# One pass of 512 columns for the first batch tile, and pair weights as one broadcast row

**Trace summary.** How to read it: one execution, slowest core, us unless ns; L and a number is a source line. 1 busy time by engine, 2 the same in 40 slices (tenths; PEclk the granted TensorE clock), 3 DMA queues, 4 the chain that set the end, 5 groups by cost and what they waited for, 6 DMA issues and landing times. The chain is left out here.

```text
span 498.4 us, 7278 instructions
## 1 busy us (share of the span) xinstructions
PE 485.6 (97%) x2328; PEld 407.2 (82%) x2328; DVE 347.4 (70%) x589; ACT 167.5 (34%) x291; POOL 154.9 (31%) x121
## 2 busy tenths in 40 slices
PE   8899699999999999999999999999999999999996
PEld 8899688888888888888887888888888888888883
DVE  3996489789957996689976944752685564642576
ACT  4542263424111311253233212422423472342321
POOL 3950199974444434477980000000000000000000
PEclk9999799999999999999999999999999999999999
DMA  9999443940292009622791075059004000000000
GB/s 229 325 222 236 133 128 99 224 100 1 53 236 51 0 18 251 151 75 74 171 245 28 2 212 126 0 113 221 3 6 163 16 1 1 0 0 0 1 1 2
DMA packets 30643, 48.81 MB, mean 98 GB/s; under 512 B 2928, under 2 KB 9108, under 8 KB 30616
## 3 DMA queue, kind: packets, MB, share of 16 engines
q1 hardware_dynamic: 17816, 27.50, 21.3%
q10 hardware_dynamic: 12800, 20.97, 18.8%
HBM read 48.46 MB, written 0.01 MB: 97 GB/s over the span
## 5 line engine op out<-in xcount | busy, mean ns | idle before, releaser
L488 PE MATMUL ps<-x_hl,w_hl 128*128 128x512 f32 (+1 forms) x576 | 213.3, 370 | 6.3 <-DVE x_hl L651 5.4
L490 PE MATMUL ps<-x_hl,w_hl 128*128 128x512 f32 (+1 forms) x576 | 212.4, 369 | 0.0
L489 PE MATMUL ps<-x_hl,w_hl 128*128 128x512 f32 (+1 forms) x576 | 211.6, 367 | 0.0
L488 PEld LDWEIGHTS ps<-x_hl,w_hl 128*128 128x128 f32 x576 | 109.7, 191 | 25.1 <-issue 5.1
L490 PEld LDWEIGHTS ps<-x_hl,w_hl 128*128 128x128 f32 x576 | 109.7, 191 | 18.2
L489 PEld LDWEIGHTS ps<-x_hl,w_hl 128*128 128x128 f32 x576 | 109.8, 191 | 18.1
L366 ACT CAST x_hl<-xT 128x512 fp32r<-128x512 f32 (+1 forms) x96 | 56.1, 585 | 155.3 <-PE ps L490 80.1
L651 DVE TENSOR_TENSOR x_hl<-xT,x_hl 128x512 fp32r<-128x512 f32 (+1 forms) x96 | 67.7, 706 | 50.2 <-ACT x_hl L366 49.3
L325 POOL TENSOR_TENSOR w_hl<-h,w_hl 128x512 fp32r<-128x512 f32 x48 | 69.9, 1466 | 37.7 <-ACT w_hl L360 35.4
L651 DVE TENSOR_TENSOR x_hl<-h,x_hl 128x512 fp32r<-128x512 f32 (+1 forms) x48 | 39.5, 827 | 27.5 <-ACT x_hl L366 26.4
L640 DVE STREAM_TRANSPOSE xT<-x_raw 128x512 f32<-128x512 f32 x80 | 52.8, 690 | 7.1 <-DMA x_raw<-in_r_x_dram 7.0
(11 more groups left out here) (91 smaller groups left out, 344.1 us busy)
## 6 DMA issues: line engine op xcount, KB each, us to landing
x_raw<-in_r_x_dram ACTq DMA_DIRECT2D x16, 1024.0 KB, 16.1
h<-in_L_rec_W_dram SPq DMA_DIRECT2D x48, 256.0 KB, 7.1
x_raw<-in_r_x_dram SPq DMA_DIRECT2D x8, 1024.0 KB, 10.1
x_raw<-in_r_x_dram ACTq DMA_DIRECT2D x4, 512.0 KB, 8.9
x_raw<-in_r_x_dram SPq DMA_DIRECT2D x4, 512.0 KB, 10.2
x_raw<-in_L_rec_W_dram SPq DMA_DIRECT2D x1, 2048.0 KB, 9.1
x_raw<-in_r_x_dram ACTq DMA_DIRECT2D x8, 128.0 KB, 7.1
x_raw<-in_r_x_dram SPq DMA_DIRECT2D x8, 128.0 KB, 8.8
```

The costliest lines, as they stand in the source:

```text
L488: pe.matmul(acc, w_hi_ap, x_hi_ap, start=start, stop=False)
L489: pe.matmul(acc, w_hi_ap, x_lo_ap, start=False, stop=False)
L490: return pe.matmul(acc, w_lo_ap, x_hi_ap, start=False, stop=stop)
```

**Timings so far.**

- time, median of 3 (lowest to highest): 498.15 us (496.71 to 498.76)
- profiled execution, its time / its span: 500.21 us / 498.4 us
- TensorE busy: 485.6 us, 97%
- VectorE / ScalarE / GpSimd busy: 70% / 34% / 31%
- granted TensorE clock, mean: 0.993
- first matmul of the first batch tile starts at: 8.46 us
- idle before the first of the three matmuls (line 488), whole kernel: 6.3 us, 5.4 of it for VectorE
- one turn of a 128x512 k-tile / its low part on VectorE: 690 ns / 706 ns
- low part of one 128x512 k-tile of W1 on GpSimd: 1466 ns
- moved by DMA in the first 10 us: 202 GB/s

**Task.**

```python
# x: (2048, 32, 64), W1: (2048, 1024), W2: (1024, 512), W3: (512, 64), Wc: (64 + 496, 1), all float32
gram = jnp.einsum('bnd,bmd->bnm', x, x)
pairs = gram[:, _IU, _JU]                     # the 496 pairs i < j
flat = x.reshape(x.shape[0], -1)
h = _batchnorm(jax.nn.relu(flat @ W1 + b1), g1, beta1)
h = _batchnorm(jax.nn.relu(h @ W2 + b2), g2, beta2)
hof = h @ W3 + b3
inter = jnp.concatenate([hof, pairs], axis=1)
return inter @ Wc + bc
```

**Change tried.** The first batch tile becomes one visit of 512 columns, and all later visit numbers fall by one. Its k-tiles come in four parts of four, each 1 MB of x in four loads. The pair weights are loaded as one row of 496 broadcast to all partitions; GpSimd multiplies each row of pairs by a mask of the partitions it belongs to, into 32 rows of 32, and VectorE sums these into the same `c_raw` as before. These 31 steps stand behind k-tile 11 of GpSimd's low parts. The constants are transposed by TensorE behind k-tile 13 of the first tile, C behind k-tile 12. The stage for W1 behind the first tile holds 8 k-tiles. SyncE takes half of the loads of the later x, ScalarE the other half.

```diff
-W_STAGE = 4
+W_STAGE = 8
 PROD = 2
 BLKS = NT // 32
 HB = NT // 2
-HALVES = (slice(0, BLKS // 2), slice(BLKS // 2, BLKS))
-V_B = TILES + 1
+V_B = TILES
 V_END = V_B + TILES
 LAG = HL_SLOTS
 WARM_UP = 22
-WC_EARLY = 20
-C_AT = KT - 6
-X_PART2_AT = 6
-PARTS = ((0, 4), (4, 8), (8, KT))
+NC = NF * (NF - 1) // 2
+NC = NF * (NF - 1) // 2
+C_AT = KT - 5
+PAR_AT = KT - 3
+FILL_AT = KT - 5
+PARTS = tuple((k, k + 4) for k in range(0, KT, 4))
+X_SP = {0: 0, 2: 1, 5: 2, 8: 3}
+X_ACT = {1: 1, 3: 2, 6: 3}
+X1_AT = KT - 6
...
+        row_is = sb("row_is", [P, NF])
+        wc_pairs = sum_in[:, 0, 0:NC]
+        c_rows_of = row(setup[:, 2:TILES, :]).rearrange("p (i j) -> p i j", j=NF)
...
-            load_w1(0, 0)
-            load_part(sp, 0, 0, (0, 1))
-            load_w1(0, 1)
-            load_part(sp, 0, 1, (0, 1))
-            for k in range(2, X_PART2_AT):
+            for k in range(KT):
                 load_w1(0, k)
-            load_part(sp, 0, 2, (0, 1))
-            for k in range(X_PART2_AT, KT):
-                load_w1(0, k)
-            for part in range(len(PARTS)):
-                load_part(sp, 1, part, (0, 1))
+                if k in X_SP:
+                    load_part(sp, X_SP[k], (0, 1))
+                if k == KT // 2:
+                    sp.dma_start(wc_pairs, Wc[HO:HO + NC, :].rearrange("a o -> o a").to_broadcast([P, NC])
+                                 ).then_inc(c_loaded, 16)
...
-            sp.wait_ge(pool_set, 1)
-            for i in range(WC_EARLY):
-                load_wc(i)
-            reload_x(sp, 1, 1, (0, 1), x_first, HALVES[0])
-            for k in range(W_STAGE):
+            sp.wait_ge(w_hi, TILES)
+            load_w1(1, 0)
+            load_w1(1, 1)
+            reload_x(sp, 1, 1, (0, 1))
+            load_w1(1, 2)
+            load_w1(1, 3)
+
+            sp.wait_ge(c_split, 2)
+            for k in range(TILES, KT):
                 load_w1(1, k)
-            for i in range(WC_EARLY, NF - 1):
-                load_wc(i)
-            reload_x(sp, 2, 1, (0, 1), x_loaded, HALVES[1])
-
-            sp.wait_ge(c_split, 2)
-            for k in range(W_STAGE, KT):
-                load_w1(1, k)
-            reload_x(sp, TILES, TILES - 1, (0, 1))
+            with sp.Fori(2, TILES) as n:
+                reload_x(sp, n, n, (0, 1))
...
+            pool.affine_select(out=row_is[:, :], in_=ones[:, 0:NF], compare_op=ALU.is_ge, fill=0.0, base=0,
+                               pattern=[[-DK, NF]], channel_multiplier=1).then_inc(pool_set, 1)
+            pool.wait_ge(pool_set, 5)
+            pool.affine_select(out=row_is[:, :], in_=row_is[:, :], compare_op=ALU.is_ge, fill=0.0, base=DK - 1,
+                               pattern=[[DK, NF]], channel_multiplier=-1).then_inc(pool_set, 1)
+            pool.memset(row(setup[:, 2:TILES, :]), 0.0).then_inc(pool_set, 1)
+
+            def fill_c():
+
+                pool.wait_ge(pool_set, 7)
+                pool.wait_ge(c_loaded, 16)
+                at = 0
+                for i in range(NF - 1):
+                    n = NF - 1 - i
+                    pool.tensor_scalar(c_rows_of[:, i, i + 1:NF], wc_pairs[:, at:at + n], row_is[:, i:i + 1], None,
+                                       ALU.mult).then_inc(c_rows, 1)
+                    at += n
...
             for k in range(KT):
                 lo_of_w1(0, k)
+                if k == FILL_AT:
+                    fill_c()
...
-                if k == 1:
-                    load_part(act, 0, 2, (2, 3))
-                if X_PART2_AT <= k < X_PART2_AT + len(PARTS):
-                    load_part(act, 1, k - X_PART2_AT, (2, 3))
-                hi_of_x(0, k, True, slice(0, HB), first=True)
-            reload_x(act, 1, 1, (2, 3), x_first, HALVES[0])
-            for k in range(KT):
-                hi_of_x(1, k, True, slice(HB, NT))
-                if k == KT // 2:
-                    reload_x(act, 2, 1, (2, 3), x_loaded, HALVES[1])
+                if k in X_ACT:
+                    load_part(act, X_ACT[k], (2, 3))
+                hi_of_x(0, k, True, first=True)
+                if k == X1_AT:
+                    reload_x(act, 1, 1, (2, 3))
...
+                    if turn_constants and k == PAR_AT:
+                        pe.wait_ge(pool_set, 4)
+                        pe.wait_ge(par_loaded, 96)
+                        pe.transpose(ps_par, par_rows, ident[0:NPAR, 0:NPAR]).then_inc(par_turned, 1)
+                    if turn_constants and k == C_AT + 1:
                         pe.wait_ge(c_built, 1)
                         pe.transpose(ps_c, c_full[:, :, :].rearrange("p j e -> p (j e)"), ident).then_inc(c_turned, 1)
...
-            tile1(0, cols=slice(0, HB), weights=0, reuse_banks=False)
-
-            pe.wait_ge(pool_set, 5)
-            pe.wait_ge(par_loaded, 96)
-            pe.transpose(ps_par, par_rows, ident[0:NPAR, 0:NPAR]).then_inc(par_turned, 1)
-            tile1(1, cols=slice(HB, NT), reuse_banks=False, turn_c=True)
-            tile1(2, pairs=0, weights=1)
+            tile1(0, weights=0, reuse_banks=False, turn_constants=True)
+            tile1(1, pairs=0, weights=1)
...
-                dve.wait_ge(c_loaded, 16 * (NF - 1))
+                dve.wait_ge(c_rows, NF - 1)
+                link(dve.tensor_reduce(c_raw[:, :], c_rows_of.rearrange("p i j -> p j i"), AX.X, ALU.add))
...
+            def turn_first(k):
+
+                lo, hi = PARTS[PART_OF[k]]
+                if k == lo:
+                    dve.wait_ge(x_part[PART_OF[k]], 64)
+                dve.transpose(turned_slot(True, k),
+                              x_raw[:, :, 32 * lo:32 * hi].rearrange("p b (f t) -> p b f t", t=hi - lo)[:, :, :, k - lo]
+                              ).then_inc(turned, 1)
...
+            def first_tile():
+
+                turn_first(0)
+                turn_first(1)
                 for k in range(KT):
-                    lo_of_x(0, k, True, slice(0, HB), True)
-                    if k + 2 < KT:
-                        turn(0, k + 2, True, 0, False)
-                    else:
-                        turn(1, k + 2 - KT, True, 1, False)
-
-            def second_half():
-
-                for k in range(KT):
-                    lo_of_x(1, k, True, slice(HB, NT), False)
-                    for kk in (2 * k + 2, 2 * k + 3):
+                    lo_of_x(0, k, True, first=True)
+                    for kk in (k + 2,) if k < 4 else (2 * k - 2, 2 * k - 1):
                         if kk < KT:
-                            turn(1, kk, True, 1, False)
-                    if k >= KT - 3:
-                        turn(2, k - KT + 3, True, new_halves=True)
-                    if k == KT // 2:
+                            turn_first(kk)
+                    if k == PAR_AT + 1:
                         dve.wait_ge(par_turned, 1)
                         dve.tensor_copy(par[:, :], ps_par).then_inc(par_ready, 1)
                     if k == C_AT:
                         build_c()
                     if k == KT - 2:
                         add_transpose_of_c()
-
-            def tile1(v, many, now=None, before=None, stats=None, many_next=True, last=False,
-                      turned_before=1):
-
-
-
-
-                cols = slice(0, NT)
+                turn(1, 0, True)
```

More of the change, by code:

```diff
@@ L76, in sem, with row @@
             return ctx.enter_context(nc.semaphore(name))
+        def row(tiles):
+            return tiles.rearrange("p n c -> p (n c)")
         w_hl = sb("w_hl", [P, KT, 2, HALF], FP32R)
@@ L139, in build @@
         ps_k = ps[0][:, 0:1]
-        x_part = [[sem(f"x_part{h}{i}") for i in range(len(PARTS))] for h in range(2)]
-        x_first = sem("x_first")
+        x_part = [sem(f"x_part{i}") for i in range(len(PARTS))]
         x_loaded = sem("x_loaded")
@@ L147, in build @@
         c_loaded = sem("c_loaded")
+        c_rows = sem("c_rows")
         par_loaded = sem("par_loaded")
@@ L195, in build @@
         VE = [K2 // 2, K2 // 2]
-        W_FROM = (0, 2, V_B)
-        W_STAGES = (KT, 2 * W_STAGE, W_STAGE)
+        W_FROM = (0, 1, V_B)
         AT_W2 = list(range(TURNED_EARLY + 1, KT, 2))
@@ L209, in w_stage @@
                 return h1[:, k // TILES, k % TILES, :]
-            return h1[:, K2 - 2 if w == 2 or k % W_STAGES[w] >= W_STAGE else K2 - 1, k % W_STAGE, :]
+            return h1[:, K2 - 1 - k % W_STAGE // TILES, k % TILES, :]
         def w1_rows(w, k):
@@ L217, in w1_rows, with load_part @@
             return W1[P * lo:P * hi, 0:HALF].rearrange("(p t) n -> t p n", t=hi - lo)[k - lo]
-        def load_part(eng, half, part, quarters):
+        def load_part(eng, part, quarters):
             lo, hi = PARTS[part]
@@ L223, in load_part, with reload_x @@
             for q in quarters:
[L224 to L228, removed]
+                eng.dma_start(x_raw[32 * q:32 * q + 32, :, 32 * lo:32 * hi],
+                              x_v[0, :, :, P * lo + q * wide:P * lo + (q + 1) * wide]).then_inc(x_part[part], 16)
+        def reload_x(eng, v, n, quarters):
```

(146 more changed lines are left out.)

7 lines of the change are left out of this document (3 added, 4 removed).

**Estimate beforehand.** The prediction took TensorE, busy 97% of the span, to bound the kernel. From 498.2 us it took 10.3 for the earlier next tile and added 1.2 for a possible slow clock: 489 us, range 485.5 to 494.

**After the run.** The kernel now needs 2.7% more time.

The changed kernel takes 511.51 us (median of 4 runs, 510.65 to 511.63), the kernel before 497.96 us beside it: the ratio is 1.0272, interval 1.0251 to 1.0293. The changed kernel's profiled execution took 511.56 us, with a span of 509.8 us and a mean granted clock of 0.976 (before: 500.21, 498.4 and 0.993).

A forecast was written before the change was run, and what follows sets the result against it.

The forecast's parts named there:

- Its spreading by GpSimd falls under TensorE's work: First tile: one early broadcast load replaces 31 small ones, and GpSimd's spreading of it hides under TensorE's work; no cost booked.
- strongest way to the other side: First tile: GpSimd's 31 steps delay the last weights' low parts, TensorE stalls over 5 us; about 500 us, slower 0.03.
- First matmul at 11.2 us: Start of first tile: from 8.46 us, 2.3 us at most for more x and about 0.8 us for VectorE.
- 512-column matmuls at 45 in 10 us from the start, without a gap: First tile: 192 matmuls of 512 columns take 42.7 us, where 384 short ones took 45.2.
- A slow clock at the start: Ahead of the first matmul: TensorE idles some 2.5 us; clock drop given 4 in 10 at 3 us, on average 1.2 us.
- 0.6 us of stall for the constants: Late first tile: constants transposed behind k-tile 13 leave VectorE one k-tile, 2.7 us, for small steps; 0.6 us stall allowed.
- The gain from the old stall: First tile of the kernel before: 4.27 us TensorE idle where VectorE awaits 31 small loads, then clock halved for 6 us.
- its 54.5 us: Start of the second tile: 11.2 + 42.7 + 0.6 = 54.5 us, 10.3 us sooner than before.

**Why the prediction was wrong.**

The forecast was 489 us, faster; measured were 511.5 us against 498.0, slower by 2.7%. The main cause is the new way to C: GpSimd's 31 small steps (10.1 us) stood behind its k-tile 11, VectorE waited 9.3 us for them and TensorE 8.7 us. With one step in place of 31 the kernel took 499.4 us, so the steps cost 12.1 us of 511.5 (10.6 us between the profiled executions).

- **"Its spreading by GpSimd falls under TensorE's work": this step failed.** It gave the work no time and no place in the order of the engines. Three engines in strict order lie on the path. ScalarE waited 6 us to issue the next tile's loads, which held back W1's k-tile 11; the 31 steps came behind that k-tile; VectorE's next split of x stood behind C. With ScalarE's issue two k-tiles later the time fell by 4.6 us, to 507.0; with the steps spread over seven k-tiles by 8.2 us, to 503.3. The forecast's strongest way to the other side was that GpSimd's steps hold back the low parts of the last weights, TensorE stalls for over 5 us, and the time is about 500 us. It had the stall, but slower got a chance of 0.03. That way was there: the low part of W1's k-tile 12 was done at about 54.4 us, which alone would be a stall of some 5.1 us (54.4 - 49.3). But VectorE's wait for C ended later, and TensorE went on only at 58.0. The 500 us stood on a sum that was too good elsewhere: with one step the kernel took 499.4 us without that stall, still more than the 495.7 us of the kernel before beside it.
- **No price for the steps.** There are 31, and each took about 0.3 us or more even where it was a few columns wide, so they are 10 us. GpSimd has idle time there, but the ring of four k-tiles paces it: each low part of W1 waits for ScalarE's high part, and that stands behind a split of x that waits for TensorE. Ahead of the steps it had 1.4 us of idle per k-tile of 2.7 us and not a free stretch of 10. That the broadcast row arrives early did hold: it had landed by 25.5 us, and the steps began at 43.1.
- **First matmul at 11.2 us, from a start at 8.46 us, 2.3 us at most for half a megabyte more of x at 202 GB/s, and 0.8 us for VectorE:** measured 11.86. The size was about right, but half a megabyte at that rate is 2.6 us, and with it the same sum gives 11.9.
- **512-column matmuls at 45 in 10 us from the start, without a gap:** the rate was right where nothing was missing, but k-tile 3 started at 23.1 us, 3.9 us later than 11.2 + 3 x 2.67. The second part of x, again 1 MB, was not yet there: VectorE stood 6.2 us for it, until 21.4. The forecast priced the larger first part and put the second at nothing. No run brought that part sooner, so that its price is read from the profiles alone.
- **A slow clock at the start, behind 2.5 us of idle, 4 in 10 at 3 us:** TensorE idled 4.15 us, and the clock did fall (0.66 between 10 and 20 us), but it cost nothing there. With 35 warm-up matmuls in place of 22 it stayed at 1.00 and the kernel took 512.1 us, since x was the limit. It was paid elsewhere: the five groups of three matmuls behind the 8.7 us stall took 5.6 us instead of 3.4 (C's transpose among them), and the first k-tile of the second batch tile 4.9 us instead of 3.3.
- **0.6 us of stall for the constants, transposed behind k-tile 13:** mis-sized. The wait ahead of k-tile 15 was 0.41 us, but ScalarE's relu of the first tile comes behind three turned k-tiles of the second, and with VectorE's lead gone TensorE waited 2.4 us more for a free bank. With the steps spread and the parameters transposed four k-tiles sooner that wait was 0.46 us, but gaps of 2.77 and 0.68 us opened ahead of it: 502.3 us against 503.3 with the steps spread alone.
- **The gain from the old stall, 4.3 us of idle and some 3 us of slow clock behind it:** it came from a profiled execution of 500.21 us. There VectorE did wait 7.63 us for the 31 small loads. Half passes with the one-row load lost that stall and took 494.9 us, against a median of 495.7 for the kernel before on the same chip, whose mean clock in most executions, 0.996 to 0.999, leaves no room for the whole of that slow stretch. The forecast took what one long execution paid for the kernel's usual price. That the stall comes and goes with the slow stretch is likely and not shown, since no other execution of the kernel before has a profile.

Stage by stage, forecast against profile: to k-tile 3, 19.2 and 23.1 us; from there to k-tile 12, 24.0 and 34.9 us; from there to the second tile, 11.3 and 16.7 us. The three differences, 3.9, 10.9 and 5.4, make up the 20.2 us by which the second tile missed its 54.5 us. The time missed by 22.5 us: to the 20.2 come 1.6 us of slow clock in the second tile's first k-tile and 2.1 us because stage times of an execution of 500.21 us were taken off a median of 498.2, and off go the 1.2 us that the forecast allowed for the slow clock and 0.2 us by which the old second tile started later than it reckoned.

**What to carry to other kernels.**

Small work moved to an idle engine is only free if both its start and the wait for its end leave room: follow, in each engine's order, what stands ahead of the first piece and who stands behind the last. An engine fed through a ring has its idle time in slices of one k-tile, and TensorE pays for a block, with what waits for its end, as far as it is longer than the lead that the ring has at that point. Before a stall is booked as a gain, compare the profiled execution's time with the median.

**What the runs showed of the hardware.**

- GpSimd's small multiplications hardly depend on their width: the 31 steps of 31 down to 1 columns took 299 to 853 ns, median 339, and 10.07 us in all, 0.325 us each by their spacing. The Trainium skill, "GPSIMD Engine Reference", section 3.1, says that GpSimd pays two software hops to dispatch an instruction where VectorE has one. The traces agree as far as they show a cost of some 0.3 us a step that hardly depends on width; no run shows how much of it is dispatch.
- VectorE's four multiplications that build C took 2.14 us while GpSimd split weights, and 0.70 us with half passes and the one-row load, where GpSimd was idle. With the steps spread they took 3.28 us beside GpSimd's low parts, and 0.70 us with the parameters transposed sooner, where those were over. The Trainium skill, "SBUF — State Buffer", section "SBUF: two separate sides", describes a port pair for which the two engines hold an exclusive lock. The traces agree in direction, and no run here isolates it.
- A turn of a 128x512 k-tile by VectorE took 1.06 to 1.14 us out of the parts of four k-tiles, where it reads every fourth element, and 0.69 us out of the whole-tile layout.
- The broadcast of 496 floats to 128 partitions was issued at 14.5 us and took 11.0 us to land, beside the loads of x and W1; in the kernel with half passes it was issued at 8.5 us and took 10.2 us.
- Behind 4.15 and 8.70 us of idle TensorE began at half of its clock (1.2 of 2.4 GHz). Behind 3.20 us in the run with one step, and behind 3.51 us with the steps spread, it began at the full rate and went to half after two matmuls, for some 3 us. Behind 3.04 us with ScalarE's issue later, and behind 3.13 us with the longer warm-up, it stayed at full. Behind 2.44 us at the change of tiles it began at full and went to half at its fifth matmul, until 79.05 us. So in these traces the length of the one idle time ahead does not tell alone whether the clock falls.
